# The second half of the first tile loaded on ACT's queue, 18 filling products instead of 24, and one ACT quantisation moved ahead of an eviction

**Trace summary.** How to read it: one execution, slowest core, us unless ns; L and a number is a source line. 1 busy time by engine, 2 the same in 40 slices (tenths; PEclk the granted TensorE clock), 3 DMA queues, 4 the chain that set the end, 5 groups by cost and what they waited for, 6 DMA issues and landing times.

```text
span 78.2 us, 1525 instructions
## 1 busy us (share of the span) xinstructions
PE 70.6 (90%) x447; PEld 44.1 (56%) x447; DVE 58.9 (75%) x221; ACT 57.9 (74%) x100; POOL 58.6 (75%) x83
## 2 busy tenths in 40 slices
PE   4999986999989999989999999999999999997700
PEld 1333532454536698877944456575486897793500
DVE  4378799989739959999999699989793995435340
ACT  4993999999369995899999979994954179434300
POOL 6972858583988799999897899688997606993900
PEclk9999999999999999999999999999999999999999
DMA  0699999999999999997616093969897689966265
GB/s 0 192 329 417 415 423 413 411 411 409 413 415 402 409 409 411 411 406 293 144 23 268 4 199 65 74 113 208 164 125 134 134 189 398 354 264 266 104 248 197
DMA packets 17096, 20.85 MB, mean 267 GB/s; under 512 B 12352, under 2 KB 12352, under 8 KB 17088
## 3 DMA queue, kind: packets, MB, share of 16 engines
q1 hardware_dynamic: 16944, 20.75, 80.9%
q10 hardware_dynamic: 144, 0.00, 0.1%
HBM read 13.67 MB, written 4.19 MB: 228 GB/s over the span
## 4 chain that ended last, share of the span: by engine, by line
PE 46%; DMA 21%; SPq 14%; DVE 13%; issue 2%; ACT 0%; DVEq 0%
DMA x_all<-in_x_dram 21%; PE bank L909 18%; SPq L199 8%; PE bank L1003 5%; PE bank L991 5%; PE bank L1031 5%; PE bank L1033 4%; PE bank L1032 4%; SPq L196 3%; PE bank L1010 3%; DVE x_all L682 3%; DVE stats L637 2%; DVE x_all L760 2%; PE bank L1016 1%; PE bank L970 1%
## 5 line engine op out<-in xcount | busy, mean ns | idle before, releaser
L909 PE MATMUL bank<-q,a1T 128*128 128x512 f16 x128 | 31.5, 379 | 0.5 <-issue 0.2
L304 POOL TENSOR_SCALAR q<-ctx_f,fixed,given 128x1024 uint8<-128x1024 f32 x16 | 19.1, 1197 | 4.9 <-DMA ctx_f<-in_ctx_dram 4.6
L909 PEld LDWEIGHTS bank<-q,a1T 128*128 128x128 f16 x128 | 11.6, 98 | 12.9 <-issue 1.7
L682 DVE SCALAR_TENSOR_TENSOR x_all<-bank,fixed,x_all 128x512 f32<-128x512 f32 x16 | 11.6, 742 | 1.5 <-PE bank L909 1.5
L637 DVE BATCH_NORM_STATS2 stats<-x_all 128x6 f32<-128x512 f32 x16 | 10.6, 685 | 2.8 <-DMA x_all<-in_x_dram 2.7
L344 POOL TENSOR_TENSOR x_all<-ctx_f,x_all 128x512 f32<-128x512 f32 x6 | 7.6, 1273 | 4.9 <-ACT ctx_f L518 4.7
L1038 PE MATMUL bank<-warm 128*128 128x512 f16 x29 | 9.7, 502 | 1.2 <-DVE warm L763 1.2
L479 ACT ACTIVATE unread<-x_all,ln 128x1024 bf16<-128x1024 f32 x8 | 9.1, 1143 | 1.5 <-DVE ln L691 1.4
L340 POOL TENSOR_TENSOR ctx_f<-bT,ctx_f 128x1024 f16<-128x1024 f32 x4 | 8.6, 2140 | 0.9 <-ACT ctx_f L510 0.7
L439 ACT ACTIVATE q<-x_all,shift,scale 128x512 uint8<-128x512 f32 x10 | 7.7, 810 | 1.9 <-DVE shift L661 1.1
L991 PE MATMUL bank<-wT,x2T 128*128 128x136 f32 x64 | 8.7, 280 | 0.0
(11 more groups left out here) (115 smaller groups left out, 127.6 us busy)
## 6 DMA issues: line engine op xcount, KB each, us to landing
ctx_f<-in_ctx_dram SPq DMA_DIRECT2D x16, 512.0 KB, 14.5
x_all<-in_x_dram SPq DMA_DIRECT2D x7, 512.0 KB, 11.7
out_dram<-x_all SPq DMA_DIRECT2D x6, 512.0 KB, 3.3
out_dram<-x_all SPq DMA_DIRECT2D x4, 256.0 KB, 2.2
wT<-in_down_dram SPq DMA_DIRECT2D x1, 544.0 KB, 15.4
x_all<-in_x_dram SPq DMA_DIRECT2D x2, 256.0 KB, 3.8
bT<-in_up_dram SPq DMA_DIRECT2D x1, 512.0 KB, 16.9
ctx_f<-ctx_f SPq DMA_TRANSPOSE x8, 3.3
```

What stands on the lines that cost most here:

```text
L304: ts(low_bytes(q2[:, k, :]), ctx_f[:, n, :], r_s2, g_z2, ALU.mult, ALU.add).then_inc(q2_ready, 1)
L682: stt(out=x_half(t, h), in0=banks[MAIN[t][h]][:, :], scalar=s12, in1=x_half(t, h), op0=ALU.mult, op1=ALU.add, accum_out=col(SUM0 + h, t)). ...
L909: return nc.tensor.matmul(banks[MAIN[t][h]][:, :], a1T[:, t, k, :], q2[:, k, H * h:H * h + H], start=(k == 0), stop=(k == K - 1))
```

**Starting point.**

| | before |
|---|---|
| median of 3 runs, us | 80.04 (79.84 to 80.19) |
| the profiled execution's own time, us | 80.09 |
| its span in the trace, us | 78.2 |
| busy share of the span: PE, DVE, ACT, POOL | 90%, 75%, 74%, 75% |
| chain that ended last: PE, DMA, SyncE's queue, DVE | 46%, 21%, 14%, 13% |
| DMA, mean over the span | 267 GB/s |

**Reference program.**

```python
def fake_quant(x, scale, zp):                     # scale 8/255, zero point 128
    q = clip(round(x / scale + zp), 0, 255)
    return (q - zp) * scale

x = x + matmul(fake_quant(layernorm(x), s1, z1), fake_quant(ctx, s2, z2))
y = layernorm(x)
logits = einsum('bsd,ed->bse', y, route_w)
topk_v, topk_idx = top_k(logits, 1)
route_weight = one_hot(topk_idx[..., 0], 8) * topk_v
h = einsum('bsd,erd->bser', y, A)
out = x + einsum('bser,eor->bso', route_weight[..., None] * h, Bw)
```

**Modification.** The second half of tile 0 is issued on ACT's queue, just ahead of the constants, instead of on SyncE's queue between the first half and tile 1. TensorE's opening fill has 18 products instead of 24. On ACT, the quantisation of the first half of tile 1 stands ahead of the eviction of the second half of the turned tile 0, instead of behind it.

```diff
@@ -46,7 +46,7 @@
     TOP = 2.0 ** 15
-    WARM = 24
+    WARM = 18
     PRE = 5
@@ -200,7 +200,6 @@
             def load_first():
                 sp.dma_start(x_half(0, 0), x_dram[0][:, 0:H]).then_inc(x0_landed, 16)
-                sp.dma_start(x_half(0, 1), x_dram[0][:, H:D]).then_inc(x_landed[0], 16)
@@ -526,6 +525,8 @@
+
+            act.dma_start(x_half(0, 1), x_dram[0][:, H:D]).then_inc(x_landed[0], 16)
             act.dma_start(given[:, :], given_in.rearrange("(a b) -> a b", a=1).broadcast_to([P, 4])).then_inc(given_landed, 16)
@@ -540,8 +541,8 @@
             quantise_half(0, 1)
             root(1)
             row_sum(0)
+            quantise_half(1, 0)
             evict_a1T(0)
-            quantise_half(1, 0)
             quantise_half(1, 1)
```

**Outcome.** The edit cost 2.6% of the run time.

The changed kernel takes 82.12 us (81.63 to 82.76, 6 runs) against 80.12 us before (79.84 to 80.46, 6 runs): the ratio is 1.0256, with a 95% interval of 1.0223 to 1.029. It is slower by 2.0 us. The profiled execution took 82.01 us, its span is 80.2 us, and its mean granted clock 0.979 (1.0 before).

What follows compares the result with a forecast made beforehand. Head bound by a chain, not throughput: constants and first tile, DVE statistics, ACT quantisation, TensorE turns. Head 0.5 to 1.4 us later, 0.25 and 0.55 absorbed: net -0.3 to +0.8, likeliest +0.5, so 80.5 us, range 79.5 to 82.0.

Steps and rivals of the forecast that it cites:

- The constants land late, and DVE waits for them: Head, ACT's queue: behind the half tile the constants land at 5.3 to 6.2 us; statistics start 1.4 to 2.3 us later.
- The first quantisation moves by 1.0 to 1.9 us: ACT in the head: later statistics, less the vanished 0.37 us wait for the second half, delay it from 7.87 us.
- the forecast's own later terms, 0.5 and 0.8 us: After the first quantisation: TensorE's saved 0.5 us in the head, and 0.25 plus about 0.55 us absorbed downstream.
- TensorE's head ends 0.5 to 1.4 us later: End of TensorE's head: the later quantisation, partly offset by the 0.68 us behind fills and DVE's 0.46 us eviction wait.
- the credit: TensorE's head: 0.68 us of first turn behind fills and the 0.46 us wait of DVE's eviction come back.
- About 0.8 us is absorbed downstream: Behind the head: 0.25 us absorbed at 22.4 us, about 0.55 before 35.7, where TensorE waits for DVE.
- The shorter fill could lower TensorE's clock: TensorE after the fill: the gap could lower its clock, several us at worst; the range holds part of that.
- The strongest other side: Constants still land by about 4.5 us, stream starts 0.4 us earlier, TensorE keeps 0.5: 79.5 us; chance of faster 0.20.
- Quantising ahead of the eviction saves nothing: ACT in the head: the new order saves ACT nothing when it waits for the shift.

**Why the forecast had the direction and missed the size.**

The main cause of the 2.0 us: the four constants, 2 KB in all, landed at 7.37 us instead of 3.9, because the second half of the first tile was issued ahead of them on ACT's queue. DVE waits for the constants before the statistics of the first tile, so everything in the head waits with it. With the queue move alone, 24 fills and the old order on ACT, the kernel took 82.07 us, as much as with the whole change (82.12); with the constants issued first and the rest of the change kept, it took 80.53. With the constants still late, but the first tile's statistics formed ahead of DVE's wait for them, the first quantisation started 0.73 us sooner than in the changed kernel and the kernel took 81.14 us. The forecast was 80.5 us, with a range up to 82.0; that the range came within 0.1 us of the result is luck, as part of its upper end was there for a loss from TensorE's clock, and that clock cost nothing.

Point by point:

1. *The constants land late, and DVE waits for them.* Right, and it carries the loss. The size was the step that failed: the forecast put their landing at 5.3 to 6.2 us, from their 3.2 us before and from the first tile's bytes, which it had under way until about 4.5 us. The bytes were through by about 3.6 us, but the constants took 6.24 us and landed at 7.37. The sum assumed engines that are busy moving data ahead of the constants. The trace shows the contrary: from 3.6 to 5.1 us the DMA moved 82 GB/s or less. Even with no load ahead of them in their queue, issued at 1.14 instead of 0.71 us, they took 4.7 us.

2. *The first quantisation moves by 1.0 to 1.9 us.* It moved by 3.02 (7.87 to 10.89 us), close to the 3.48 of the constants less the wait for the second half, 0.37 us, which went as forecast. With 3.02 in the place of 1.0 to 1.9, the forecast's own later terms, 0.5 and 0.8 us, would have left about 1.7 us of loss: the landing is what the forecast missed by.

3. *TensorE's head ends 0.5 to 1.4 us later.* The forecast named 0.68 us for fills in front of the first turn and 0.46 us for an eviction that waited; its range takes off only about 0.5 us. At the first turn 0.56 us came back (+2.46 against +3.02), but little of it lasted: from the first quantisation to the third tile's ACT works almost without a gap, 6.93 us before and 6.92 after, and the third tile's quantisation is 3.01 us late. A wait of TensorE or DVE beside a saturated ACT was no credit. The first turn of the fourth tile came at 22.76 instead of 19.83 us (+2.93), so 0.09 us was left of the credit.

4. *About 0.8 us is absorbed downstream.* Nearly as forecast in the end, 0.89, but not on TensorE's path alone. (The forecast's own sum is off: a head late by 0.5 to 1.4 us less 0.8 gives -0.3 to +0.6 us, not +0.8.) TensorE's offset falls from 2.93 us to 2.50 at its first turn of a finished tile (27.09 against 24.59), ahead of which it had idled 0.25 us, and to 1.69 at the first low-rank product (37.42 against 35.73), where it had waited for DVE: 1.24 us in all. Then 0.35 us is given back at 56.4 us, where TensorE waits for the transposed tile 7. 2.93 - 1.24 + 0.35 = 2.04 us, and 2.0 was measured. The 0.35 comes by another path. GpSimd, released by ACT's root for the fifth tile, starts on that tile's scale 2.67 us late (24.71 against 22.04) and wins back only 0.5 of it: its part of tile 3 lets SyncE's queue issue a transposition at 51.08 instead of 48.88 us. Tile 7's transposition stands behind that one in the queue and goes out at 53.13 instead of 50.51, though ACT's own work for it came only 1.66 us late (50.92 against 49.26). So GpSimd carried the late head past the places where TensorE had slack.

5. *The shorter fill could lower TensorE's clock.* It did: after 4.06 us of idle TensorE ran at a granted clock of 0.51 and 0.64 in the windows from 13 to 17 us; 0.50 is the lower of its two levels, 1.2 of 2.4 GHz. The page "TensorE: Matmul & The Clock Gate" of the Trainium skill (Part 1: The HAM clock gate) says that an idle array falls back to that level, and this trace agrees. The length of the idle did not decide alone: with the constants issued first the clock fell after 3.47 us of idle, and with the statistics moved ahead of the wait for the constants it stayed full after 3.59. The fall cost nothing that can be measured: with 34 filling products instead of 18, and the clock full in those windows, the kernel took 82.02 us. ACT set the pace there.

6. *The strongest other side: the constants land by 4.5 us, and the time is 79.5 us.* Not so as the change stands. With the constants issued first they landed by 4.15 us, and the kernel took 80.53 us, still 0.57% above the kernel before (0.24 to 0.9%): then it was the half tile that came late, at 6.9 us instead of 5.35, and the first quantisation started at 9.45 us. The stream did not come earlier either: the tile whose landing ended a wait at 28.51 us came at 28.97.

7. *Quantising ahead of the eviction saves nothing.* No run shows a gain or a loss from it: without it and without the shorter fill, with the queue move alone, the kernel took 82.07 us, as long as with the whole change.

The delayed loads are a second limit, not far behind. The tile whose landing ended a wait at 28.5 us came at 30.1, 1.60 us late, close to the 1.69 that TensorE was late at the first low-rank product. With the constants issued at 1.14 instead of 0.71 us and nothing else changed, the kernel lost 0.94 us and that tile was 0.91 us late; the chain that ended last ran through its landing, so there the stream set the end. With the queue move alone the stream was at most 1.27 us late in an execution that lost 1.62, and the chain ran from the constants through the head, so there it was the head.

What stays open is why the DMA nearly stopped while the constants were under way. The constants are in flight in that stretch in every run in which it happens, and in the two kernels that issue them first, before and with only their place put back, no slice from 2.7 to 12 us is below 165 GB/s. That their small packets stop the other loads was not tried.

**What to carry to other kernels.**

Before a load is put on a queue, look at what else that queue carries and who waits for it first: here a transfer of 2 KB, on which the whole head hung, cost 2.0 us when it lost the first place to one of 256 KB, and 0.9 us when it was issued 0.43 us later in a queue of its own. A load that lands earlier is worth only what the wait behind it ends earlier: the half tile landed about 1.4 us sooner, and DVE, still waiting for the constants, could not use it. And a gap on one engine is credit only if the engine that feeds it is not itself busy without a break.

**What the runs showed of the hardware.**

The time of a tiny transfer depended strongly on its place. The constants took 3.2 us when issued at 0.71 us, first in their queue; 4.7 us when issued at 1.14 us, still alone in their queue; and 6.2 us when issued at 1.13 us behind 256 KB of the same queue (6.1 to 6.6 in the four runs with that order). In the last two the DMA moved little for over a microsecond with large loads outstanding (at most 103 GB/s from 3.0 to 4.8 us and at most 82 from 3.6 to 5.1), which was not expected.

The half tile landed 3.2 us after its issue on ACT's queue ahead of the constants, at 3.9 us, against 5.35 us before on SyncE's queue, when DVE's wait for it ended; behind the constants on ACT's queue it was there only at 6.9 us. The page "DMA: Bandwidth & Descriptors" of the Trainium skill (Queues, rings and completion order) says that each DMA engine takes the descriptors of one queue in their order. The traces agree: whichever of the two was second on ACT's queue came about 3 us after the other (7.4 against 3.9, 6.9 against 4.15). The same page of the Trainium skill (Issuing engines are not separate DMA queues) says that issuing from several engines saves only the time to issue, usually small beside the transfer. Here more moved than that: the time to issue is 0.47 us (0.71 against 1.18 us), and the landing moved by three times as much in one order, and by 1.6 us the other way in the other order.
